# Delta attention: 32x32 blocks on four array positions for the products of the inverse and for level scores 0 to 4

## The chip, the cores and the metric

One core of a Trainium2 chip runs the whole program, all in float32. The metric is the device time of one execution in microseconds, the median of several runs. Every time below that comes from the trace is of one profiled execution.

## What is computed

The reference is a decoder of two layers over 64 sequences of 64 tokens and 256 channels: attention, cross attention and a mixture of experts in each. The attention of the second layer is a gated delta rule over 16 heads, and this is the part that is changed:

```python
x = x + _L1_attn_ref(_layernorm(x, axis=-1), ...)      # 16 heads, key and value width 128

def step(S, inp):                                      # inside _L1_attn_ref, one token of a scan over time
    q_t, k_t, v_t, g_t, b_t = inp
    S = S * jnp.exp(g_t)[..., None]                    # a decay of its own for each key channel
    kv = jnp.einsum('bhk,bhkv->bhv', k_t, S)
    delta = (v_t - kv) * b_t[..., None]
    S = S + k_t[..., None] * delta[..., None, :]
    o_t = jnp.einsum('bhk,bhkv->bhv', q_t * scale, S)
    return (S, o_t)
```

## The kernel before

The program has six phases; the fourth, `delta_attention`, replaces the scan over 64 tokens by matrix work on whole sequences. A unit is one head of a group of eight sequences (`USEQ` = 8, 512 tokens), and there are 128 units. Sequences lie in pairs: j = 0 to 3 counts the pairs, and the two sequences of a pair take partitions 0 to 63 and 64 to 127.

The decayed products of queries and keys are built in six levels (`LEVELS` = 6). At level l a sequence is cut into runs of s = 2^l tokens; the later run of each two is scored against the earlier one. `level_keys` (VectorE) makes the decayed operands `kq` and `ks`, `level_product` (L2911, its matmuls at L2922) multiplies them into a PSUM bank `ps_level`, 8 matmuls a level, one per sequence, with 128x64 stationary and 64 moving columns (32 of queries and 32 of keys). `masked` (VectorE) takes out of that the entries that belong to the level: into `NT` for the keys and into `QT` for the queries.

The inverse of the unit lower triangular matrix of a sequence is then doubled level by level, l = 1 to 5: `product_t` (L2935) makes T = N W for the lower halves, `copy_t` (ScalarE, L2689) brings T to SBUF, `product_x` (L2945) makes X = W T, and `next_w` (VectorE, L2566 to L2571) subtracts it from W and turns W. Each of the two products is 8 matmuls with 64x64 stationary and 64 moving columns; the two sequences of a pair lie on two positions of the array.

Work runs as a software pipeline of six stages, A to F: in one step of the loop the engines work on six units at once, each engine in an order written out by hand (`tensor_step`, `vector_step`, `scalar_step`, `pool_step`), with semaphores between them. A holds the projections (L2857) and the taps of the convolution (ScalarE's first tap L2697); B the silu (L2761), the squares (L2768), the sums over channels (L2871), their turn (L2878, copied at L2709), GpSimd's `features` (L2337 to L2357), their turn (L2883), the hidden layer (L2717), the second layer (L2894) and the two small outputs (L2724); C the decays, the levels and the turned values (L2907); D the inverse; E the outputs (L2961), which wait for ScalarE's copy of `mT` (L2748); F the addition to x. The loop body holds two steps (`at(p + 3, 0)` and `at(p + 3, 1)`); it is passed 61 times, with a written-out prologue of six steps and an epilogue of five. TensorE's order in a step is that of `tensor_step`: the products of one unit's inverse and another's levels stand between the sums, turns and small layers of a third.

Of the kernel before, what the change touches and what calls it, by code (L numbers as in the profile page):

```python
# [14 lines left out]
P = 128  # L15
# [2045 lines left out]
def delta_attention(nc, x_sb, ident, w):  # L2061
    with ExitStack() as ctx:
# [39 lines left out]
        mask_a = mem.sbuf("d_mask_a", [P, LEVELS - 1, 4, HALF])  # L2102
        N0, NT, T = mem.sbuf("d_N0", [P, 2, 4, S]), mem.sbuf("d_NT", [P, LEVELS - 1, 4, S]), mem.sbuf("d_T", [P, 4, S])
        QT, vT, W = two("QT", [P, 4, S]), two("vT", [P, UT]), two("W", [P, 2, 4, S])
# [50 lines left out]
        def lower(ap, s):  # L2155
            return ap.rearrange("p (n two s) -> p n two s", two=2, s=s)[:, :, 0, :]

        def lower_first(ap, s):
            return ap.rearrange("p (n two s) -> p two n s", two=2, s=s)

# [37 lines left out]
        with nc.Block() as block:  # L2198
# [244 lines left out]
            def _(dve):  # L2443
# [22 lines left out]
                first.settle()  # L2466
                dve.wait_ge(sems["masks_ready"], 1)
                nc.vector.memset(all_heads[:, :, NEGA + 1], 0.0).then_inc(sems["heads_ready"], 1)
                dve.wait_ge(sems["heads_ready"], 1)
                dve.wait_ge(sems["g1_ready"], GROUPS)  # L2470

# [169 lines left out]
            def _(act):  # L2641
# [44 lines left out]
                def copy_t(D_, l):  # L2686
                    act.wait_ge(sems["t_ps"], nth(D_, LEVELS - 1, l))
                    wait_count(act, sems["x_ps"], nth(D_, LEVELS - 1, l - 1))
                    nc.scalar.copy(T[:, :, 0:HALF], ps_t.rearrange("p (j n) -> p j n", j=4)[:, :, 0:HALF]).then_inc(sems["t_ready"], 1)  # L2689

# [135 lines left out]
            def _(pe):  # L2826
# [19 lines left out]
                def half_rows(b):  # L2846
                    return slice(b % 2 * S, (b % 2 + 1) * S), b // 2

                def projection(u, j, k):
                    if k == 1:  # L2850
# [59 lines left out]
                def level_product(u, l):  # L2910
                    if l == 0:  # L2911
                        wait_count(pe, sems["filled"], nth(u, LEVELS, 0))
                    elif l == 2:
                        pe.wait_ge(sems["vT_ready"], u.n)
                    elif l == 4:
                        pe.wait_ge(sems["filled"], nth(u, LEVELS, 2))
                    pe.wait_ge(sems["kq_ready"], nth(u, LEVELS, l + 1))
                    stationary = qkv[u.i][:, KEY, :] if l == 0 else ks[:, l - 1, :]
                    for b in range(USEQ):
                        rows, j = half_rows(b)  # L2920
                        at = l % 2 * 4 * S + j * S
                        last = nc.tensor.matmul(ps_level[l // 2 % 2][rows, at:at + S], stationary[:, b * S:(b + 1) * S], kq[:, l, :, b, :], start=True, stop=True)  # L2922
                    last.then_inc(sems["level_ps"], 1)

                def product_t(u, l):
# [5 lines left out]
                    else:  # L2931
                        hold(pe, sems["w_sub"], nth(u, LEVELS - 2, l - 1))
                    for b in range(USEQ):
                        rows, j = half_rows(b)
                        last = nc.tensor.matmul(ps_t[rows, j * S:(j + 1) * S], NT[rows, l - 1, j, :], lower_first(W[i][rows, 0, j, :], 2 ** l), start=True, stop=True)  # L2935
                    last.then_inc(sems["t_ps"], 1)

                def product_x(u, l):
# [3 lines left out]
                    hold(pe, sems["t_ready"], nth(u, LEVELS - 1, l))  # L2942
                    for b in range(USEQ):
                        rows, j = half_rows(b)
                        last = nc.tensor.matmul(ps_x[rows, j * S:(j + 1) * S], W[i][rows, 1, j, :], T[rows, j, :], start=True, stop=True)  # L2945
                    last.then_inc(sems["x_ps"], 1)
# [187 lines left out]
```

## Time and profile before

| | |
|---|---|
| median of 3 runs | 6972.33 us |
| lowest and highest | 6967.33 and 6981.13 us |
| span of the profiled execution | 6964.3 us |
| matmul / weight load busy | 5747.8 / 4031.1 us |
| VectorE / ScalarE / GpSimd busy | 5091.3 / 3753.1 / 3102.7 us |
| the loop of the delta phase, 60 passes after the first | 3764.4 us |

The engines are called PE (matmul), PEld (weight load), DVE (VectorE), ACT (ScalarE), POOL (GpSimd) and SP in the rows. Busy time is the time in which an engine had an instruction in work; the matmul count is twice that of the program, since a float32 matmul runs as two. The granted clock (PEclk) is the share of full speed that TensorE was given.

### The profile page before, as it was taken

How to read it: one execution, taken by the hardware profiler on the slowest of the kernel's cores; microseconds unless marked ns; L12 is line 12 of the kernel's file. 1: busy time of each engine (PE TensorE's matmuls, PEld its weight loads, DVE VectorE, ACT ScalarE, POOL GpSimd, SP SyncE). 2: the span in 40 equal slices, each digit the busy share in tenths (PEclk: the TensorE clock that was granted, in tenths of full speed). 3: DMA queues.
4: the chain of work that ended last, by engine and by line, in shares of the span. 5: the costliest groups of instructions: out<-in, count | busy, mean ns of one | idle time of the engine just before them, and what ended most of it. 6: DMA issues, size and time to landing. Idle time of an engine off the chain costs nothing. (4 is left out here: it accounts for less than half of the span.)

```text
span 6964.3 us, 201035 instructions
## 1 busy us (share of the span) xinstructions
PE 5747.8 (83%) x68832; PEld 4031.1 (58%) x68833; DVE 5091.3 (73%) x11259; ACT 3753.1 (54%) x7483; POOL 3102.7 (45%) x5159
## 2 busy tenths in 40 slices
PE   5878999879377888888888888888888888688584
PEld 4757888645135555555555555655555555577342
DVE  6966777652357888888888888888888888655564
ACT  2324444302146767666666767676666767477121
POOL 2320000130336666666666666666666666400403
PEclk9989999889689999999999999999999999899697
DMA  1000000112300000000000000000000000001213
GB/s 34 0 17 6 5 5 5 43 49 81 86 18 15 13 16 16 13 16 13 16 13 16 13 16 15 14 16 13 16 13 16 13 16 14 10 13 35 100 63 102
DMA packets 137622, 172.75 MB, mean 25 GB/s; under 512 B 29104, under 2 KB 112144, under 8 KB 136720
## 3 DMA queue, kind: packets, MB, share of 16 engines
q1 hardware_dynamic: 125200, 137.43, 6.4%
q0 software_dynamic: 12288, 33.57, 1.5%
q8 instruction: 79, 1.29, 0.1%
q14 instruction: 55, 0.45, 0.0%
HBM read 128.74 MB, written 42.21 MB: 25 GB/s over the span
## 5 line engine op out<-in xcount | busy, mean ns | idle before, releaser
L2519 DVE TENSOR_TENSOR d_kq<-d_qkv,d_pre 128x512 f32<-128x512 f32 x768 | 567.0, 738 | 207.8 <-ACT d_pre L2743 207.8
L2484 DVE SCALAR_TENSOR_TENSOR d_y<-d_ps_kv,d_head,d_y 128x504 f32<-128x504 f32 (+2 forms) x768 | 561.8, 732 | 53.0 <-ACT d_y L2697 34.6
L2857 PE MATMUL d_ps_kv<-d_xnT,d_wqkv 128*128 (+1 forms) x1024 | 545.9, 659 | 38.4 <-issue 16.6
L1589 POOL MEMSET m_earlier<- 128x64 f32 x2 | 0.3, 152 | 1262.9 <-POOLq L3084 1262.9
L2945 PE MATMUL d_ps_tx<-d_T,d_W 64*64 64x64 f32 x10240 | 447.8, 228 | 107.1 <-ACT d_T L2689 107.1
L2945 PEld LDWEIGHTS d_ps_tx<-d_T,d_W 64*64 64x64 f32 x10240 | 365.9, 138 | 189.1 <-issue 160.1
L2935 PEld LDWEIGHTS d_ps_tx<-d_W,d_NT 64*64 64x64 f32 x10240 | 349.6, 134 | 208.5 <-issue 206.2
L2345 POOL TENSOR_TENSOR d_roots<-d_radicand,d_power 128x20 f32<-128x20 f32 x128 | 459.3, 3588 | 10.0
L2922 PE MATMUL d_ps_level<-d_kq,d_ks 128*64 128x64 f32 x10240 | 441.4, 229 | 0.7 <-ACT d_vT L2660 0.7
L2935 PE MATMUL d_ps_tx<-d_W,d_NT 64*64 64x64 f32 x10240 | 437.8, 225 | 2.7 <-DVE d_W L2566 2.7
L2689 ACT COPY d_T<-d_ps_tx 128x128 f32<-128x128 f32 x640 | 169.8, 265 | 458.3 <-PE d_ps_tx L2935 455.3
L1629 POOL DMA_INDIRECT m_xn<-m_rows_out,m_homes x128 | 121.3, 947 | 596.1 <-DMA m_rows_out<-m_ye 557.7
L2922 PEld LDWEIGHTS d_ps_level<-d_kq,d_ks 128*64 128x64 f32 x10240 | 352.8, 138 | 53.8 <-ACT d_vT L2660 0.8
L2337 POOL TENSOR_TENSOR d_radicand<-d_st,d_stat_eps 128x12 f32<-128x12 f32 x128 | 58.6, 458 | 729.0 <-ACT d_st L2709 729.0
L2566 DVE TENSOR_TENSOR d_W<-d_W,d_ps_tx 128x128 f32<-128x128 f32 x512 | 150.3, 293 | 266.6 <-PE d_ps_tx L2945 263.9
L2961 PE MATMUL d_ps_do<-d_mT,d_vT 128*128 128x128 f32 x1024 | 150.3, 292 | 206.2 <-ACT d_mT L2748 206.2
L2857 PEld LDWEIGHTS d_ps_kv<-d_xnT,d_wqkv 128*128 128x128 f32 x1024 | 187.5, 204 | 202.1 <-issue 172.6
L2528 DVE TENSOR_TENSOR d_pre<-d_pre 128x256 f32<-128x256 f32 x640 | 274.6, 429 | 24.0
L2484 DVE SCALAR_TENSOR_TENSOR d_y<-d_ps_q,d_head,d_y 128x504 f32<-128x504 f32 (+2 forms) x384 | 276.5, 720 | 17.8 <-ACT d_y L2697 8.7
L2871 PE MATMUL d_ps_m<-d_prods,d_pick 128*32 128x512 f32 x2048 | 248.0, 601 | 48.2 <-ACT d_prods L2768 28.8
L2713 ACT COPY d_featT<-d_ps_m 16x128 f32<-16x128 f32 x128 | 32.5, 254 | 468.4 <-PE d_ps_m L2883 468.4
L1983 PE MATMUL m_ps<-m_wgu,m_xgT 128*128 x576 | 253.7, 564 | 26.6 <-issue 13.2
(461 smaller groups left out, 16669.7 us busy)
## 6 DMA issues: line engine op xcount, KB each, us to landing
d_wqkv<-in_d_wqkv SPq DMA_DIRECT2D x128, 384.0 KB, 3.1
m_xg<-m_rows_in SPq DMA_DIRECT2D x144, 128.0 KB, 2.0
m_rows_out<-m_ye SPq DMA_DIRECT2D x144, 128.0 KB, 1.7
b_ctx<-in_ctx SPq DMA_DIRECT2D x64, 128.0 KB, 2.0
d_wg<-in_d_wg SPq DMA_DIRECT2D x128, 64.0 KB, 2.6
x_sb<-in_x SPq DMA_DIRECT2D x8, 512.0 KB, 7.5
m_wgu<-in_m_wgu SPq DMA_DIRECT2D x2, 2048.0 KB
out<-x_sb SPq DMA_DIRECT2D x8, 512.0 KB, 3.5
```

The source lines that it names most:

```text
L1983: last = nc.tensor.matmul(bank[2 + i][:, 0:F2], xgT[i][:, k, :], wgu[:, k, bass.ds(off, F2)], start=(k == 0), stop=(k == KT - 1))
L2345: nc.gpsimd.tensor_tensor(root[:, :, F_L2:F_L2 + 5], radicand[:, :, :], power[:, :, :], ALU.pow).then_inc(sems["feat_ready"], 1)
L2484: ins = nc.vector.scalar_tensor_tensor(out3, in3, head[A.i][:, tap:tap + 1], out3, ALU.mult, ALU.add)
L2519: nc.vector.tensor_tensor(dst, src, by, ALU.mult).then_inc(sems["kq_ready"], 1)
L2528: step(nc.vector.tensor_tensor(upper(pre[:, :], s), upper(pre[:, :], s), total, ALU.mult))
L2566: nc.vector.tensor_tensor(left, left, less.rearrange("p j (n s) -> p j n s", s=s), ALU.subtract).then_inc(sems["w_sub"], 1)
L2689: nc.scalar.copy(T[:, :, 0:HALF], ps_t.rearrange("p (j n) -> p j n", j=4)[:, :, 0:HALF]).then_inc(sems["t_ready"], 1)
L2857: last = nc.tensor.matmul(ps_qkv[j], wqkv[u.i][:, j, kt, :], xnT[:, kt, tokens(u)], start=(kt == 0), stop=(kt == KT - 1))
L2871: last = nc.tensor.matmul(ps_m[c * COLS:(c + 1) * COLS, :], pick[:, 1 - r:1 - r + COLS], prods[:, m, :], start=(r == 0), stop=(r == 1), ti ...
L2922: last = nc.tensor.matmul(ps_level[l // 2 % 2][rows, at:at + S], stationary[:, b * S:(b + 1) * S], kq[:, l, :, b, :], start=True, stop=True)
L2935: last = nc.tensor.matmul(ps_t[rows, j * S:(j + 1) * S], NT[rows, l - 1, j, :], lower_first(W[i][rows, 0, j, :], 2 ** l), start=True, stop ...
L2945: last = nc.tensor.matmul(ps_x[rows, j * S:(j + 1) * S], W[i][rows, 1, j, :], T[rows, j, :], start=True, stop=True)
```

## The change

A product on 64 rows and 64 columns becomes products on the 32x32 blocks that are not zero or not needed, and four matmuls with 32 stationary columns stand on four array positions where two with 64 stood on two. For `product_t` and `product_x` a block is 32 rows by 32 columns with 32 moving columns (only the lower halves, `lower`, are multiplied); at level 5 `product_t` takes the block off the diagonal (`r ^ 1`). For levels 0 to 4 the 64 tokens of a sequence are two halves that don't meet, so each matmul has 128 rows, 32 columns and 2 x 16 moving columns. Level 5 stays as it was. `T` is half as wide. Since parts of the bank `ps_level[0]` are no longer written, it is set to zero once on VectorE, for which that engine's wait for `g1_ready` comes earlier.

```diff
-        ..., T = ..., mem.sbuf("d_T", [P, 4, S])
+        ..., T = ..., mem.sbuf("d_T", [P, 4, HALF])
...
                 dve.wait_ge(sems["masks_ready"], 1)
+                dve.wait_ge(sems["g1_ready"], GROUPS)
+                nc.vector.memset(ps_level[0], 0.0)
                 nc.vector.memset(all_heads[:, :, NEGA + 1], 0.0).then_inc(sems["heads_ready"], 1)
                 dve.wait_ge(sems["heads_ready"], 1)
-                dve.wait_ge(sems["g1_ready"], GROUPS)
...
-                    nc.scalar.copy(T[:, :, 0:HALF], ps_t.rearrange("p (j n) -> p j n", j=4)[:, :, 0:HALF]).then_inc(sems["t_ready"], 1)
+                    nc.scalar.copy(T[:, :, :], ps_t.rearrange("p (j n) -> p j n", j=4)[:, :, 0:HALF]).then_inc(sems["t_ready"], 1)
...
+                def quarter(r):
+                    return slice(r * HALF, (r + 1) * HALF)
+
...
-                    for b in range(USEQ):
-                        rows, j = half_rows(b)
+                    for j in range(4):
                         at = l % 2 * 4 * S + j * S
-                        last = nc.tensor.matmul(ps_level[l // 2 % 2][rows, at:at + S], stationary[:, b * S:(b + 1) * S], kq[:, l, :, b, :], start=True, stop=True)
+                        if l < LEVELS - 1:
+                            for r in range(4):
+                                b, part = 2 * j + r // 2, slice(r % 2 * (HALF // 2), (r % 2 + 1) * (HALF // 2))
+                                scores = ps_level[l // 2 % 2][quarter(r), at:at + S].rearrange("p (m n) -> p m n", m=2)
+                                last = nc.tensor.matmul(scores[:, :, part], stationary[:, j * P + r * HALF:j * P + (r + 1) * HALF], kq[:, l, :, b, part], start=True, stop=True)
+                        else:
+                            for b in (2 * j, 2 * j + 1):
+                                rows, _ = half_rows(b)
+                                last = nc.tensor.matmul(ps_level[l // 2 % 2][rows, at:at + S], stationary[:, b * S:(b + 1) * S], kq[:, l, :, b, :], start=True, stop=True)
...
-                    for b in range(USEQ):
-                        rows, j = half_rows(b)
-                        last = nc.tensor.matmul(ps_t[rows, j * S:(j + 1) * S], NT[rows, l - 1, j, :], lower_first(W[i][rows, 0, j, :], 2 ** l), start=True, stop=True)
+                    for j in range(4):
+                        for r in range(4):
+                            rows, to = quarter(r), r ^ 1 if l == LEVELS - 1 else r
+                            last = nc.tensor.matmul(ps_t[quarter(to), j * S:j * S + HALF], NT[rows, l - 1, j, quarter(to % 2)], lower(W[i][rows, 0, j, :], 2 ** l), start=True, stop=True)
...
-                    for b in range(USEQ):
-                        rows, j = half_rows(b)
-                        last = nc.tensor.matmul(ps_x[rows, j * S:(j + 1) * S], W[i][rows, 1, j, :], T[rows, j, :], start=True, stop=True)
+                    for j in range(4):
+                        for r in range(4):
+                            rows = quarter(r)
+                            last = nc.tensor.matmul(ps_x[rows, j * S:j * S + HALF], W[i][rows, 1, j, quarter(r % 2)], T[rows, j, :], start=True, stop=True)
```

`HALF` is 32, `S` is 64 and `P` is 128.

## Rows read from the trace of the kernel before

**Rows 1.** Windows: from:to in us, length, then busy us (instructions) by engine
```profile
core 0: us, PE busy (x) PEld busy (x) DVE busy (x) ACT busy (x) POOL busy (x), PEclk, DMA share, GB/s
2143.00:2205.26 62.26, 55.60 (x685) 36.20 (x684) 50.12 (x111) 39.05 (x80) 37.83 (x63) 0.96 0.06 16
2205.26:2267.53 62.27, 54.97 (x702) 36.35 (x704) 52.12 (x121) 43.20 (x87) 41.73 (x75) 1.00 0.05 15
2205.26:5969.62 3764.36, 3339.05 (x41884) 2203.20 (x41885) 3130.45 (x7201) 2592.61 (x5161) 2504.23 (x4440) 0.99 0.05 14
```
**Rows 2.** Timeline of ACT in one step: start us, length us, line, operation [idle before]
```profile
3190.96 0.61 ACT L2768 ACTIVATE d_prods<-d_qkv 128x512 f32<-128x512 f32 x1
...
3195.73 0.18 ACT L2709 COPY d_st<-d_ps_m 128x32 f32<-128x32 f32 x1 [0.90 <-PE d_ps_m L2878]
...
3208.09 0.27 ACT L2689 COPY d_T<-d_ps_tx 128x128 f32<-128x128 f32 x1 [0.20 <-PE d_ps_tx L2935]
...
3213.11 0.67 ACT L2697 ACTIVATE d_y<-d_ps_kv,d_head 128x512 f32<-128x512 f32 x1
```
**Rows 3.** Timeline of PE in the same step and the start of the next
```profile
3191.68 1.92 PE L2871 MATMUL d_ps_m<-d_prods,d_pick 128*32 128x512 f32 x16 [0.49 <-issue]
3193.53 0.69 PE L2922 MATMUL d_ps_level<-d_kq,d_qkv 128*64 128x64 f32 x16
...
3195.06 0.64 PE L2878 MATMUL d_ps_m<-ident,d_sumsT 128*128 128x128 f32 x4
3195.62 0.68 PE L2935 MATMUL d_ps_tx<-d_W,d_NT 64*64 64x64 f32 x16
3196.24 0.69 PE L2922 MATMUL d_ps_level<-d_kq,d_ks 128*64 128x64 f32 x16
...
3207.37 0.68 PE L2935 MATMUL d_ps_tx<-d_W,d_NT 64*64 64x64 f32 x16
...
3209.62 1.98 PE L2857 MATMUL d_ps_kv<-d_xnT,d_wqkv 128*128 x4
...
3216.87 1.13 PE L2961 MATMUL d_ps_do<-d_mT,d_vT 128*128 128x128 f32 x8 [1.54 <-ACT d_mT L2748]
```
**Rows 4.** Timeline of POOL in the same step
```profile
3196.06 0.60 POOL L2337 TENSOR_TENSOR d_radicand<-d_st,d_stat_eps 128x12 f32<-128x12 f32 x1 [5.62 <-ACT d_st L2709]
...
3203.43 0.20 POOL L2357 TENSOR_TENSOR d_roots<-d_unity,d_cosine 128x4 f32<-128x4 f32 x1
```
**Rows 5.** Groups of PE by form, whole span: count | busy us, mean ns | idle before
```profile
L2945 PE MATMUL d_ps_tx<-d_T,d_W 64*64 64x64 f32 x10240 | 447.8, 228 | 107.1 <-ACT d_T L2689 107.1
...
L1008 PE MATMUL b_ps_b<-b_pT_self,b_vblk 128*32 128x64 f32 x2048 | 36.1, 224 | 0.0
```
**Rows 6.** The page's DMA queues, whole span: packets, MB, share of 16 engines
```profile
q8 instruction: 79, 1.29, 0.1%
```
**Rows 7.** DMA view of the first pass of the loop (2143 to 2206 us)
```profile
q8 instruction: 5, 0.08, 0.6%
```
**Rows 8.** DMA view of the later passes, all that moved; issues: KB, us to landing
```profile
q1 hardware_dynamic: 34272, 54.28, 4.8%
...
d_wqkv<-in_d_wqkv SPq DMA_DIRECT2D x118, 384.0 KB, 3.1
d_wg<-in_d_wg SPq DMA_DIRECT2D x120, 64.0 KB, 2.6
```
**Rows 9.** The line of the loop, PE's sequencer: duration ns min/median/max
```profile
L2145 PEldq COMPARE_BRANCH  x61: 76/211/214, 2205.3 to 5969.6; - x61
```
**Rows 10.** Windows of PE alone, from the outputs on, in two steps
```profile
3028.00:3031.50 3.50, 3.42 (x25) 0.54 0.00 0
3185.80:3189.30 3.50, 3.49 (x28) 1.00 0.00 0
```
**Rows 11.** Timeline of PE: outputs of other steps
```profile
3028.08 1.87 PE L2961 MATMUL d_ps_do<-d_mT,d_vT 128*128 128x128 f32 x8 [1.59 <-ACT d_mT L2748]
...
3185.81 1.13 PE L2961 MATMUL d_ps_do<-d_mT,d_vT 128*128 128x128 f32 x8 [1.74 <-ACT d_mT L2748]
```

More of the change, by code:

```diff
@@ L2102, in delta_attention @@
         mask_a = mem.sbuf("d_mask_a", [P, LEVELS - 1, 4, HALF])
-        N0, NT, T = mem.sbuf("d_N0", [P, 2, 4, S]), mem.sbuf("d_NT", [P, LEVELS - 1, 4, S]), mem.sbuf("d_T", [P, 4, S])
+        N0, NT, T = mem.sbuf("d_N0", [P, 2, 4, S]), mem.sbuf("d_NT", [P, LEVELS - 1, 4, S]), mem.sbuf("d_T", [P, 4, HALF])
         QT, vT, W = two("QT", [P, 4, S]), two("vT", [P, UT]), two("W", [P, 2, 4, S])
@@ L2156, in lower @@
             return ap.rearrange("p (n two s) -> p n two s", two=2, s=s)[:, :, 0, :]
-        def lower_first(ap, s):
-            return ap.rearrange("p (n two s) -> p two n s", two=2, s=s)
         def nth(u, per, k):
```

## The prediction

> **What bounds the kernel now.** I read the page first: TensorE (PE) is the busiest engine, and the pipelined loop fills 3764 of the 6964 us [rows 1]. An average names no bound, so I then read one unit's step on each engine in order of time. Two rows of the windows view frame it: an undisturbed pass of the loop (two units) takes 62.27 us, the mean pass 62.74 (3764.36 / 60) [rows 1].
>
> In such a step the work that is never early runs over three engines. ScalarE (ACT) works without a gap from the copy of T (3208.09) to the squares of the next step; one step earlier that ends at 3190.96 + 0.61 = 3191.57 [rows 2]. PE's sums start right after it, at 3191.68, and behind them on PE's in-order queue stand level product 0 and the turn of the sums, 3195.06 [rows 3]. ACT copies that at 3195.73 [rows 2], POOL makes the features from 3196.06, the last at 3203.43 [rows 4], then PE turns them, ACT makes the hidden layer, and PE the second layer and behind it, at 3207.37, product T of level 5 [rows 3]; ACT copies that T at 3208.09, after 0.20 idle [rows 2]. The circle closes.
>
> Of the 15 products per unit that change, only two lie on it: **level product 0** and **product T of level 5**. The rest stand beside POOL (3196 to 3203.6), or in front of PE's idle 1.54 us before the outputs, where PE waits for ACT's copy of mT [rows 3].
>
> **The products, part by part.** Each is now 8 matmuls, which the trace shows as 16 (float32 runs in two passes), with a weight load each. It becomes 16, shown as 32. One takes 0.62 us from its first matmul to the next group's (3195.62 to 3196.24) [rows 3]; long averages are 43 to 44 ns per matmul (447.8 us / 10240) [rows 5]. That 32 narrow matmuls on four positions cost less has a near row: another phase runs 128x32 weights with 64 moving columns on four positions at 17.6 ns each (36.1 / 2048) [rows 5]. At that pace a product costs 32 x 17.6 = 0.56 us; but here the moving side is halved too. If four positions pass a round in half the time that two take now, 0.62 less some 0.15 of start and drain gives 0.24 + 0.15 = 0.38 us. I take 0.38, a saving of **0.23 us** (bounds 0.05 to 0.28), since the stream is half as long as in the nearest row.
>
> The Trainium skill speaks against this: TensorEngine Tiling (Array Packing), section Instruction Overhead, says that a matmul has some 60 cycles of overhead on trn2 and that a tiling factor shouldn't be taken from a dimension already small; at 25 ns by that figure the product would cost 0.80 us, 0.18 more than now. The 17.6 ns of rows 5 disagree, measured at four positions.
>
> On the path: level 0 gives 0.23, and T of level 5 gives 0.23 (0.20 of it is ACT's idle before the copy): **0.46 us a step, 0.92 a pass**. The other 13 cost and give nothing while covered: those between turned sums and turned features by POOL's 7.6 us, T and X of level 1 by ACT's work before mT, X of level 4 by ACT's table load and hidden layer. DVE's subtractions come earlier with them; DVE isn't on the circle.
>
> **Small edits.** The copy of T moves the same 128x128 elements; a contiguous target gives nothing. The memset of a PSUM bank on DVE runs once, and the wait for g1 is moved ahead of the semaphore that POOL and PE wait for; both together at most 1 us, once, most of it behind ACT's g1 copies. I count zero.
>
> **The part that isn't in the diff: code.** PE runs 41884 matmuls and as many weight loads in 60 passes, 698 of each a pass [rows 1]. The change adds (16 - 8) x 2 x 15 = 240 of each per unit, 480 a pass: 1178 of each, 2356 instructions for 1396, plus the same waits. Instructions come by DMA: PE's queue brought 79 blocks, 1.29 MB, so 16.3 KB each; PE's share of the first pass through the loop was five, for 1369 matrix instructions, so a block holds some 270; and in the 60 later passes the loop fetched none [rows 1, 6 to 8]. So the buffer holds this loop, some 6 blocks. The new loop is some 9.5 blocks, and no row shows that such a loop stays in. If not, the jump back finds its first block overwritten, and PE stands until it has come, once a pass. I forecast that.
>
> The Trainium skill, Runtime: NRT & Kernel Launch, section Instruction fetch mechanics, gives PE 128 KiB for 2048 instructions in blocks of 16 KiB, and says that a taken branch to a block that isn't held forces a fetch before execution goes on. The trace agrees on the block; no run here shows the size or the miss.
>
> **Price of the miss.** The jump back now takes 211 ns, 76 where it isn't taken [rows 9]. A miss is nowhere in the trace. Lower bound 1.2 us, a block's packet alone (0.6% of 16 engines' 63 us, over five) [rows 7]. Loads of 64 KB and 384 KB land 2.6 and 3.1 us after their issue [rows 8]; upper bound 3.8, the smaller load's time and a second block. I take **2.6**, the row nearest in size that holds the whole way from request to landing.
>
> What it delays: PE's next work is projection KEY, 3209.62 to 3211.60; ACT's first tap needs it at 3213.11, 1.51 later [rows 2, 3]. ACT is then 0.23 earlier by T of level 5, so the slack is 1.28. PE will have stood 2.6 us and more. After 1.59 us idle in front of the outputs the clock fell in the step shown: granted 0.54 of full over 3.5 us, half speed (1.2 for 2.4 GHz), and the outputs took 1.87 for 1.13 us [rows 10, 11]. KEY behind a longer idle would lose up to its own 1.85 us; I take 1.4, because part of the slow stretch passes before KEY starts (bounds 0 and 1.85). Queued behind ACT's first tap are the decay logs, mT and the squares, so the whole circle shifts by 2.6 + 1.4 - 1.28 = **2.72 us a pass**. The idle 1.54 before the outputs then closes in that step; DVE's errors shift with KEY, and POOL's decays behind them keep pace with ACT.
>
> **Sum.** 2.72 - 0.92 = 1.80 us a pass, times 60 = 108 us. On the profiled span: 6964.3 + 108 = 7072; the median of runs stands 8.0 above the span, so **7080 us**, 1.5% slower. With 3.8 and 1.85 it would be 60 x (4.37 - 0.92) = 207, so 7179; with 2.0 and 0.9, 60 x (1.62 - 0.92) = 42, so 7014; with 1.2 and no fall of the clock the slack covers all, which is rival A. Own range 7010 to 7160.
>
> **Rivals.**
> *A. The loop stays in the buffer (or a miss costs under about 1.3 us, which the slack covers).* For it: no fetch in 60 passes now, and nothing shows where the buffer ends. Then 60 x 0.92 = 55 us are won: 6917. Against that, the clock: today it costs 60 x (62.74 - 62.27) = 28 us, by drops after PE's idle [rows 1, 10]. PE grows idler by 13 x 0.23 = 3 us a step in the covered places; if drops double, 28 are lost: 6945. I take 6930. It decides for faster as long as the miss stays below 1.28 + 0.92 less what the clock takes.
> *B. Four positions don't quicken the products* (the pace stays 17.6 ns, saving 0.05 each), with the miss. For it: 17.6 is the quickest pace in any row. Then a pass gains 0.2 and the slack is 1.46: 60 x (2.54 - 0.2) = 140, so 7112. That the change doesn't do what it says is this rival.
> *C. The miss costs nothing, but the clock falls wherever PE is now idler*: each step at half speed in the outputs and projections. A disturbed step costs about 0.9 us (1.87 for 1.13 on the outputs and more on X of level 1 and the projections, less the 0.49 by which PE waits before the sums); with every step disturbed 60 x (1.8 - 0.47 - 0.92) = 25, so 6997.
>
> **How the numbers follow.** Forecast 0.68, A 0.19, B 0.08, C 0.05. The buffer's size is the one thing not shown, and growth from 6 blocks to over 9 is large, hence A's low chance. Runs of this kernel tell about 0.2% (14 us) from no change. Faster: most of A, 0.15. Same: the edge of A, C's low side and a cheap miss, 0.08. Slower: 0.77. The range 6930 to 7150 takes in A's value and most of the forecast's own range.
>
> **What would show it.** Block fetches in every pass of the loop, about 10 on PE's queue, and PE idle for 2 to 3.5 us once every second step ahead of projection KEY, with ACT idle before the first tap of KEY: the miss. No fetches in the loop: rival A. Group starts 0.38 us apart: the products' price; 0.56: rival B. The clock below 1 in KEY: the clock's term. One of the two steps of a pass, 31.06 us from outputs to outputs in the step shown [rows 3, 11], should grow by over 2 us, the other not. A loop that still fits makes the prediction wrong in sign.

## The result, and the profile after

| | before | after |
|---|---|---|
| median | 6973.77 us (4 runs, 6967.33 to 6981.13) | 7571.74 us (4 runs, 7564.52 to 7595.38) |
| ratio | | 1.0864, interval 1.0851 to 1.0878 |
| span of the profiled execution | 6964.3 us | 7568.6 us |
| blocks of code on PE's queue, whole program | 79 [rows 6] | 754 |

The change makes the kernel 598 us slower, 8.6%. The sign was forecast, the size was not: 7080 us, with a range up to 7150.

The loop carries nearly the whole loss. This row of the windows view is the 60 passes of the changed kernel, with the columns of rows 1 (length, busy time and count of each engine, granted clock, DMA share, GB/s):

```profile
2211.20:6569.97 4358.77, 3513.43 (x70704) 2207.39 (x70693) 3247.39 (x7201) 2605.35 (x5161) 2638.75 (x4440) 0.80 0.05 15
```

A pass takes 4358.77 / 60 = 72.65 us; before it was 62.74. That is 9.91 more, times 60 = 594 of the 604 us by which the span grew. The clock is the surprise: 0.80 over the whole loop, against 0.99 [rows 1]. TensorE's matmuls are counted as x70704 for x41884; both are the 60 passes.

Two rows of the kernel after show the part that was forecast. The first is from the DMA view between 2300 and 6500 us (queue, packets, MB, share), where rows 8 have no instruction queue at all; the second is the loop's jump, with its shortest, median and longest time, to be set beside rows 9:

```profile
q8 instruction: 637, 10.44, 1.1%
L2145 PEldq COMPARE_BRANCH  x61: 83/3579/3955, 2211.2 to 6570.0; - x61
```

4200 us hold 57.8 passes, so 637 blocks are 11.0 a pass. The jump back, 211 ns before, now takes 3.58 us in the median. The loop body doesn't stay in PE's buffer, and PE waits at every jump.

PE's timeline shows what follows (start, duration, instruction, idle before it and what ended that):

```profile
3152.83 3.78 PE L2858 MATMUL d_ps_kv<-d_xnT,d_wqkv 128*128 x4 [3.81 <-issue]
...
3175.21 2.07 PE L2993 MATMUL d_ps_out<-d_wo,d_oT 128*128 x4 [1.40 <-DVE d_oT L2585]
3177.21 0.65 PE L2944 MATMUL d_ps_tx<-d_W,d_NT 32*32 32x32 f32 x32
...
3188.35 3.78 PE L2858 MATMUL d_ps_kv<-d_xnT,d_wqkv 128*128 x4
...
3194.62 0.45 PE L2944 MATMUL d_ps_tx<-d_W,d_NT 32*32 32x32 f32 x32
3195.01 0.66 PE L2908 MATMUL d_ps_level<-ident,d_qkv 128*128 128x128 f32 x4
...
3209.89 2.07 PE L2993 MATMUL d_ps_out<-d_wo,d_oT 128*128 x4 [1.98 <-DVE d_oT L2585]
```

The reader is to see four things. PE stands 3.81 us ahead of projection KEY, and KEY then takes 3.78 us for 1.98 [rows 3]: half clock. KEY takes 3.78 us again at 3188.35, with nothing idle before it and no jump: both steps of a pass run slowly. A product group at full clock is followed 0.39 us later by the next group (3194.62 to 3195.01), so the products did become as quick as forecast. And a new wait has come up, on VectorE's gated output ahead of the first output projection (1.40 and 1.98 us); from there on PE runs at half clock, 2.07 us for the projection's 1.13. The next two rows show the first output projection of the kernel before, which doesn't wait, and the changed kernel's windows row for the 14 us behind the second wait, with a granted clock of 0.50:

```profile
3198.49 1.13 PE L2983 MATMUL d_ps_out<-d_wo,d_oT 128*128 x4
3209.90:3224.00 14.10, 13.38 (x293) 10.12 (x293) 10.37 (x23) 5.95 (x15) 7.81 (x18) 0.50 0.02 3
```

So there were two candidates for the 9.9 us: the missed jump with what it delays, and a clock that falls without it, because the quicker products leave TensorE idle.

### The profile page after: what moved, and what is told of

It reads as the page before. It is cut to its first block and busy times, and to the rows that moved or that the text cites. A ratio compares the mean times of both kernels' runs of the same rounds, so it can differ in the third digit from the quotient of the medians.

```text
span 7568.6 us, 262475 instructions
## 1 busy us (share of the span) xinstructions
PE 5924.5 (78%) x99552; PEld 4030.8 (53%) x99553; DVE 5212.1 (69%) x11260; ACT 3765.7 (50%) x7483; POOL 3239.2 (43%) x5159
## 5 line engine op out<-in xcount | busy, mean ns | idle before, releaser
L2858 PE MATMUL d_ps_kv<-d_xnT,d_wqkv 128*128 (+1 forms) x1024 | 720.4, 842 | 337.8 <-issue 234.3
L2955 PE MATMUL d_ps_tx<-d_T,d_W 32*32 32x32 f32 x20480 | 342.4, 211 | 168.9 <-ACT d_T L2687 168.8
L2489 DVE TENSOR_TENSOR d_prods<-d_ps_q,d_qkv 128x512 f32<-128x512 f32 x128 | 88.5, 692 | 526.8 <-PE d_ps_q L2863 526.8
L2385 POOL TENSOR_TENSOR d_sumsT<-d_sumsT,d_z 128x512 f32<-128x512 f32 x128 | 163.4, 1277 | 672.0 <-DVE d_sumsT L2500 672.0
L2955 PEld LDWEIGHTS d_ps_tx<-d_T,d_W 32*32 32x32 f32 x20480 | 272.9, 123 | 265.3 <-issue 239.6
L2944 PEld LDWEIGHTS d_ps_tx<-d_W,d_NT 32*32 32x32 f32 x20480 | 264.6, 124 | 270.6 <-issue 268.3
L2993 PE MATMUL d_ps_out<-d_wo,d_oT 128*128 (+1 forms) x512 | 224.1, 582 | 209.6 <-DVE d_oT L2585 209.4
L2522 DVE TENSOR_TENSOR d_suf<-d_suf,d_pre 128x256 f32<-128x256 f32 x640 | 363.5, 568 | 0.0
L2944 PE MATMUL d_ps_tx<-d_W,d_NT 32*32 32x32 f32 x20480 | 341.1, 212 | 2.4 <-DVE d_W L2564 2.0
L2695 ACT ACTIVATE d_y<-d_ps_kv,d_head 128x512 f32<-128x512 f32 x256 | 176.2, 688 | 279.9 <-PE d_ps_kv L2858 279.8
```

The source lines that it names most:

```text
L2522: step(nc.vector.tensor_tensor(lower(suf[:, :], s), lower(suf[:, :], s), total, ALU.mult))
L2695: nc.scalar.activation(y[:, j, :], ps_qkv[j], ACT.Copy, scale=head[A.i][:, tap:tap + 1]).then_inc(sems["tap_ready"], 1)
L2858: last = nc.tensor.matmul(ps_qkv[j], wqkv[u.i][:, j, kt, :], xnT[:, kt, tokens(u)], start=(kt == 0), stop=(kt == KT - 1))
L2944: last = nc.tensor.matmul(ps_t[quarter(to), j * S:j * S + HALF], NT[rows, l - 1, j, quarter(to % 2)], lower(W[i][rows, 0, j, :], 2 ** l), ...
L2955: last = nc.tensor.matmul(ps_x[rows, j * S:j * S + HALF], W[i][rows, 1, j, quarter(r % 2)], T[rows, j, :], start=True, stop=True)
L2993: last = nc.tensor.matmul(dst[:, j * D:(j + 1) * D], oT[:, at:at + P], wo[:, E.h, :], start=True, stop=True)
```

## The experiments

**Separating the two.** The first run writes TensorE's passes out, so that there is no jump. (Only TensorE's loop is written out; the other engines keep theirs.) This edit and those below are shortened, and their comments are added here.

```diff
-            with eng.Fori(0, UNITS // 2 - 3) as p:
-                at(p + 3, 0)
-                at(p + 3, 1)
+            for q in range(3, UNITS // 2):      # TensorE only
+                at(q, 0)
+                at(q, 1)
```

> The changed kernel, with TensorE's loop over the passes written out: the same matmuls in the same order, but no jump back, so no jump can miss. Theory M (the missed jump, some 3.6 us once a pass, and what it delays, make the 9.9 us a pass): the loss goes away and what is left is the gain on the circle, so 6900 to 7000 us, and the granted clock over the passes comes back to 0.95 or more. Theory K (the quicker products leave TensorE with less to do, its clock falls to half, and that makes the 9.9 us; the jump is a small part): 7350 to 7550 us, the clock about 0.80. A time between says that both count, in the ratio in which it divides 6930 and 7570. Blocks of code must now be fetched in order, about 10 a pass; if that stalls too, the time doesn't fall although no jump is left, and TensorE's idle time put down to issue would show where.

Measured: 7294.87 us, ratio 1.0451 [1.0419, 1.0483]. The row of the windows view between 2300 and 5900 us:

```profile
2300.00:5900.00 3600.00, 3099.83 (x62409) 1987.52 (x62401) 2849.45 (x6360) 2302.00 (x4558) 2325.66 (x3919) 0.80 0.05 16
```

Without a jump 277 us are gone and 321 remain, at an unchanged clock of 0.80. Both theories hold a part.

Three more runs look at each cause alone. A loop body of two passes in the kernel before (`at(p * 2 + 4 + m, i)` for m in 0, 1) misses half as often, with the products untouched:

> The kernel before with its products untouched, but TensorE's loop body made of two passes instead of one (30 rounds of some 3028 instructions instead of 60 of some 1514). The body is then longer than that of the changed kernel, so the jump back should miss 30 times; the products, and with them TensorE's load, stay. Theory M: a miss costs 10.8 us (9.9 a pass and the 0.9 gained on the circle), so 30 x 10.8 = 325 us more, 7300 us. Theory K: only the jump's own 3.6 us less a slack of 1.5 us, 30 x 2.1 = 63 us more, 7035 us; the clock stays near 0.98. If the jump doesn't miss here, the time stays and no blocks are fetched in the passes.

Measured: 7113.0 us, 1.0198 [1.0181, 1.0215]. Its jump, between 2300 and 5900 us:

```profile
L2148 PEldq COMPARE_BRANCH  x28: 3307/3482/3783, 2334.6 to 5850.6; - x28
```

Every jump misses. 139 us over 30 misses are 4.6 us each, between the two theories: more than the 2.1 us of the jump with its slack, less than 10.8.

The opposite case is the kernel before with shorter products and no more code:

```diff
-ps_t[rows, j * S:(j + 1) * S], NT[rows, l - 1, j, :], lower_first(W[i][rows, 0, j, :], 2 ** l)
+ps_t[rows, j * S:j * S + HALF], NT[rows, l - 1, j, :], lower(W[i][rows, 0, j, :], 2 ** l)
-ps_x[rows, j * S:(j + 1) * S], W[i][rows, 1, j, :], T[rows, j, :]
+ps_x[rows, j * S:j * S + HALF], W[i][rows, 1, j, :], T[rows, j, 0:HALF]
```

> The kernel before with products T and X still from 64x64 blocks on two positions, but only 32 moving columns each instead of 64 (the second half of each is never read): as many instructions as before, no growth of the code, and 10 of 15 products quicker by about a third. Level products untouched. Theory M: no miss, so no loss; T of level 5 on the circle gives 0.1 to 0.2 us a step, 12 to 24 us in all, 6945 to 6970 us, the clock above 0.95. Theory K: TensorE gets idler by about the same work as in the change for 10 of its 15 products, so the clock falls and the time rises, by 2/3 of 600 us at most, 7150 to 7370 us.

Measured: 7114 and 7115 us in two runs, 7249 and 7277 in two others (median 7181.92). The profiled execution is one of the two short ones. First the windows row of the kernel before, then that of this run:

```profile
2300.00:5900.00 3600.00, 3193.12 (x40025) 2106.33 (x40024) 2993.04 (x6888) 2478.80 (x4932) 2395.28 (x4242) 0.99 0.05 15
2300.00:5900.00 3600.00, 3290.31 (x38758) 2159.23 (x38756) 2997.80 (x6662) 2397.80 (x4773) 2444.93 (x4108) 0.92 0.05 14
```

But for the memset and the moved wait, which it has from the change, the program does nothing but less work on TensorE, and it is 140 us slower in its shortest runs. PE's busy time goes up, 3290 us for 3193 in the same stretch, and the granted clock is 0.92 for 0.99: part of the work runs at half clock. That is theory K, without any code growth.

The two products of the prediction's circle alone:

> Only level product 0 and product T of level 5, the two on the circle, are made from 32x32 blocks on four positions; the other 13 stay at 64 on two. TensorE's body grows from some 1514 to some 1642 instructions. Theory M: if this body still fits, no miss, and the circle gains 0.46 us a step, 60 x 0.92 = 55 us, so 6917 us; if it doesn't fit, the whole loss of a miss, about 7500 us. Theory K: little changes in TensorE's load, so a small gain or loss, 6917 to 7000 us.

Measured: 7020.57 us, 1.0068 [1.0051, 1.0085], with no block fetched between 2300 and 6000 us. Not the 55 us won, but 47 lost; the clock was 0.97.

**Is it the load, and does writing out cost by itself?** The next runs answer both. The written-out changed kernel gets its 64 moving columns back in T and X, the second half of them unread:

```diff
-ps_x[rows, j * S:j * S + HALF], W[i][rows, 1, j, quarter(r % 2)], T[rows, j, :]   # T 32 wide
+ps_x[rows, j * S:(j + 1) * S], W[i][rows, 1, j, quarter(r % 2)], T[rows, j, :]    # T 64 wide, zeros behind
```

> The changed kernel with the loop written out as in the first run of this study (7295 us, no jump back), and in products T and X 64 moving columns again in place of 32, the second half of them read by nobody: the same number of matmuls, on the same four positions, with the same blocks, only each one longer. Theory K (the quicker products leave TensorE too little to do and the clock falls): more work gives a shorter time, the granted clock over the passes rises from 0.80 to 0.93 or more, and the time falls to 6950 to 7080 us. Theory S (the loss that stays without the jump comes from fetching the written-out code, or from the narrow blocks themselves, not from the load): the clock stays near 0.80 and the time near 7295 us or above, since every product is now longer.

Measured: 6960.0 us, 0.9989 [0.9979, 0.9998]:

```profile
2300.00:5900.00 3600.00, 3052.81 (x67787) 1973.68 (x67791) 2994.07 (x6906) 2492.01 (x4957) 2418.12 (x4260) 0.98 0.06 17
```

Longer matmuls, in the same number and order, take 335 us off the time, and the clock comes back from 0.80 to 0.98. Theory S is out.

> The kernel before with TensorE's loop over the passes written out and nothing else: its code, some 6 blocks a pass, now has to be fetched in order all the time. This is the control for the written-out form. If fetching in order is hidden: 6960 to 6985 us, same clock as before (0.988 over the passes). Theory S (fetching costs): some 6 blocks a pass against 10 in the written-out changed kernel, so 0.6 of the 320 us that the latter lost, 7100 to 7200 us.

Measured: 6988.31 us, 1.0027 [1.0016, 1.0037]. Writing out costs 0.27%, 18 us; no large part of what the first run had left.

A filler of two unread matmuls ahead of the outputs, on a PSUM bank that is free there:

```diff
+if C and E:
+    wait_count(pe, sems["filled"], nth(C, LEVELS, 0))
+    for m in range(2):
+        nc.tensor.matmul(ps_level[0][:, 0:4 * S], wsv[:, :], xnT[:, 0, 0:4 * S], start=True, stop=True)
 if E:
     outputs(E)
```

> The kernel before with two matmuls added per step that nobody reads (128x128 weights, 256 moving columns each, some 1.0 us together), in TensorE's idle time of 1.4 to 1.7 us ahead of the outputs, where its clock falls in some steps. Theory K: the idle time shrinks to 0.4 to 0.6 us, the clock stays at 1.00 through the passes, every pass takes about the 62.1 to 62.3 us of an undisturbed one instead of 62.74 on average, and the time falls by 60 x 0.5 = 30 us, 6935 to 6950 us. If the clock's falls cost nothing on the path: 6972 us, same. If the filler comes into the way of the outputs (their operand ready sooner than TensorE is done): 120 steps x up to 0.5 us, up to 7030 us.

Measured: 6955.76 us, 0.9982 [0.9971, 0.9993], with the clock at 1.00 in the same stretch. Half of what was expected, but of that sign: 2 x 120 useless matmuls make the kernel before a little faster.

> Level product 0 and T of level 5 alone on four positions (7020 us by itself), with the same filler of some 1.0 us ahead of the outputs. In the kernel without the filler the undisturbed step takes 31.0 us and the mean one 31.72, and the clock over its passes is 0.968. Theory K: with the clock at 1.00 every step takes 31.0 us, so 120 x 0.72 = 86 us less, 6935 us, no better than the kernel before with the same filler, because GpSimd's features, which now meet VectorE at another moment, take 0.5 us longer and eat the 0.46 us that the two products give. The theory of the prediction (the two products give 0.46 us a step): 120 x 0.46 = 55 us under the kernel before with the filler, 6885 us. If the loss of the two products alone isn't one of the clock: 7020 us.

Measured: 6977.24 us, 1.0006 [0.9997, 1.0016]: 21 us slower than the same filler without the quick products, at a clock of 0.99. Neither theory's number was met; the prediction's gain of 55 us is absent. The timelines of PE and ACT show where it goes. First the filler on the kernel before, then on the circle's two products:

```profile
3026.38 1.92 PE L2871 MATMUL d_ps_m<-d_prods,d_pick 128*32 128x512 f32 x16 [0.44 <-ACT d_prods L2768]
3029.77 0.63 PE L2878 MATMUL d_ps_m<-ident,d_sumsT 128*128 128x128 f32 x4
3038.74 0.27 PE L2883 MATMUL d_ps_m<-ident,d_roots 128*16 128x128 f32 x1 [0.24 <-POOL d_roots L2357]
3043.05 0.27 ACT L2689 COPY d_T<-d_ps_tx 128x128 f32<-128x128 f32 x1 [0.20 <-PE d_ps_tx L2935]
3056.97 0.61 ACT L2768 ACTIVATE d_prods<-d_qkv 128x512 f32<-128x512 f32 x1
```

```profile
3033.28 1.92 PE L2875 MATMUL d_ps_m<-d_prods,d_pick 128*32 128x512 f32 x16 [0.44 <-ACT d_prods L2769]
3036.34 0.64 PE L2882 MATMUL d_ps_m<-ident,d_sumsT 128*128 128x128 f32 x4
3045.82 0.27 PE L2887 MATMUL d_ps_m<-ident,d_roots 128*16 128x128 f32 x1 [0.24 <-POOL d_roots L2357]
3049.93 0.27 ACT L2690 COPY d_T<-d_ps_tx 128x128 f32<-128x128 f32 x1
3063.86 0.61 ACT L2769 ACTIVATE d_prods<-d_qkv 128x512 f32<-128x512 f32 x1
```

Sums to turned sums: 3.39 us, then 3.06. Level product 0 gives 0.33, more than the 0.23 booked. From the turned features to ACT's copy of the T of level 5: 4.31 us, then 4.11, since the copy's idle 0.20 is gone; ACT's squares at the end of its chain come 18.23 us, then 18.04, behind the turned features. So T of level 5 gives its 0.2 too. But from the turned sums to the turned features it is 8.97 us, then 9.48: GpSimd takes 0.51 longer, and that takes back what both products give. Over the steps between 2300 and 5900 us it is 8.84 us in the mean, then 9.45.

**Sizes.** The next runs put prices on the two parts.

> Only the level products 0 to 4 are made from 32x32 blocks on four positions; T and X stay 64 wide on two. TensorE's loop body grows from some 1514 to some 1834 instructions. Theory of the load (the clock falls where the products' ends leave TensorE idle; in the run with 64 moving columns, which also had the quick level products, it stayed at 0.984 over the passes): 6940 to 6990 us, clock over the passes 0.95 or more, no block fetched in the passes. If a body of 1834 doesn't fit, some 8 blocks are fetched a pass and it takes 7100 us or more. If the level products by themselves bring the clock down: 7050 to 7250 us without a fetch.

Measured: 7022.15 us in the median, 1.0083 [1.0057, 1.011], runs from 6978 to 7056. In the profiled execution, the shortest, the jump between 2250 and 6000 us was

```profile
L2145 PEldq COMPARE_BRANCH  x60: 83/211/4931, 2262.2 to 5972.2; - x60
```

so nearly all jumps were short, but three took 4.70 to 4.93 us. A body of some 1834 instructions is at the edge. Whether more misses made the longer runs isn't settled: only one execution has a profile.

> The level products alone on four positions, with the filler ahead of the outputs of the run before this study's last but one (two matmuls, some 1.0 us, read by nobody), which held the clock at 1.00 in the kernel before. If the clock holds here too, every step takes the 30.8 to 31.0 us that undisturbed steps took with quick level products and long T and X, so 120 x 0.2 to 0.4 us less than the kernel before with the filler (6956 us): 6910 to 6935 us. If GpSimd's features take as much longer as level product 0 comes sooner: 6950 to 6960 us. If the clock falls in another place: 6980 us and more.

Measured: 6969.72 us, 0.9996 [0.9985, 1.0007]. Nothing is won; by the expectation's own terms it lies between GpSimd's longer features and a clock that falls elsewhere (0.99 in the stretch). Its body is longer than the last one by the filler's 16 instructions, and yet its profiled execution fetched no block between 2300 and 5900 us, with jumps of 0.22 us. So at this length the count alone doesn't tell whether a jump misses.

> The changed kernel in its loop, with 64 moving columns again in T and X: the code of the changed kernel, instruction for instruction, and its jump back, but the load that kept the clock up in the written-out form (6960 us). The difference to that is the missed jump alone, at a good clock. The prediction's price: 2.72 us a pass, 60 x 2.72 = 163 us, 7123 us. The price that the two runs with a missed jump gave (277 us between the changed kernel and its written-out form; 139 us for 30 misses of the two-pass loop): 4.6 us a miss, 277 us, 7237 us. If the lower clock after the miss spreads here too, 7300 us or more.

Measured: 7299.08 us, 1.0457 [1.0436, 1.0478]. Against the written-out form that is 339 us, 5.65 a pass. The prediction's 2.72 is less than half of that, and 4.6 is too small too. PE's timeline of one pass shows why the jump's cost doesn't end with KEY:

```profile
3030.74 3.44 PE L2861 MATMUL d_ps_kv<-d_xnT,d_wqkv 128*128 x4 [3.53 <-issue]
...
3038.00 1.13 PE L2974 MATMUL d_ps_do<-d_mT,d_vT 128*128 128x128 f32 x8
...
3063.05 1.98 PE L2861 MATMUL d_ps_kv<-d_xnT,d_wqkv 128*128 x4
...
3070.53 1.13 PE L2974 MATMUL d_ps_do<-d_mT,d_vT 128*128 128x128 f32 x8 [1.79 <-ACT d_mT L2749]
...
3072.20 3.60 PE L2861 MATMUL d_ps_kv<-d_xnT,d_wqkv 128*128 x4
```

In the step behind the miss the idle time ahead of the outputs closes, as forecast. In the other step it is 1.79 us, and projection VALUE behind it (3072.20) runs at half clock, 3.60 for 1.98. Between 2300 and 5900 us a step, taken from the start of its sums to that of the next, lasts 35.60 us in the mean with the jump in it and 32.69 without; in the written-out form it lasts 31.25. So the step with the jump loses 4.35 us and the other one 1.44.

> Products T of all levels and X of levels 1 to 3 from 32x32 blocks on four positions, each with 64 moving columns, so that the load stays; X of levels 4 and 5 and all level products as before. TensorE's loop body is then some 2026 instructions, between the 1642 that fetched nothing and the 2474 that fetched some 11 blocks a pass. If it fits: no block in the passes, 6960 to 6990 us. If it doesn't: 8 or more blocks a pass and 7100 to 7240 us.

Measured: 7265.29 us, 1.0415 [1.0397, 1.0432], and between 2300 and 6000 us on its queue:

```profile
q8 instruction: 494, 8.09, 0.9%
```

A body of some 2026 instructions doesn't fit. With 64 moving columns in the narrow products its loss, 291 us, is put down to the jump.

**What is behind the missing gain, and behind the clock.** If GpSimd's features lose to VectorE what level product 0 gives, then a shorter VectorE must let the gain appear. Both runs cut the running products of the decays to their first block and have the filler:

```diff
-nc.vector.tensor_tensor(lower(suf[:, :], s), lower(suf[:, :], s), total, ALU.mult)
+nc.vector.tensor_tensor(lower(suf[:, :], s)[:, 0:1, :], lower(suf[:, :], s)[:, 0:1, :], total[:, 0:1, :], ALU.mult)   # upper(pre) likewise
```

> The kernel before with the filler, and the running products of the decays on VectorE (two a level, 0.42 us each, levels 0 to 4) cut to their first block: work is left out here, so the result is another one; the order and the waits stay. VectorE has up to 10 x 0.35 = 3.5 us less a step, and GpSimd's features meet it less. This is the base for the next run. If VectorE's own chain sets the step: 120 x 1 us or more gone, below 6840 us. If the circle over ScalarE, TensorE and GpSimd sets it, only what GpSimd's features gain by meeting VectorE less: 120 x 0.3 to 0.6 us, 6885 to 6920 us.

> The same cut of VectorE's running products (the same work left out) with level product 0 and T of level 5 on four positions, and the filler. To be read against the run before. If GpSimd's features lost to VectorE what the two products gave, then with VectorE shorter the gain appears: 120 x 0.33 to 0.46 us, 40 to 55 us less than the run before. If VectorE's chain sets the step: no difference (within 15 us).

Measured: 6917.95 us (6917.09 to 6919.33) without the quick products, 6900.38 us (6895.93 to 6901.28) with them. Work is left out in both, so only the difference counts: 17.6 us, for the 40 to 55 expected. The turns, first without and then with the quick products (the starts of two steps of the latter, and the windows row of the second):

```profile
3044.74 1.92 PE L2871 MATMUL d_ps_m<-d_prods,d_pick 128*32 128x512 f32 x16 [0.49 <-issue]
3048.13 0.63 PE L2878 MATMUL d_ps_m<-ident,d_sumsT 128*128 128x128 f32 x4
3056.65 0.28 PE L2883 MATMUL d_ps_m<-ident,d_roots 128*16 128x128 f32 x1
```

```profile
3011.13 1.92 PE L2875 MATMUL d_ps_m<-d_prods,d_pick 128*32 128x512 f32 x16 [0.60 <-ACT d_prods L2769]
...
3041.54 1.92 PE L2875 MATMUL d_ps_m<-d_prods,d_pick 128*32 128x512 f32 x16 [0.49 <-issue]
3044.59 0.63 PE L2882 MATMUL d_ps_m<-ident,d_sumsT 128*128 128x128 f32 x4
3053.12 0.28 PE L2887 MATMUL d_ps_m<-ident,d_roots 128*16 128x128 f32 x1
3041.54:3072.56 31.02, 28.92 (x386) 19.70 (x386) 24.15 (x59) 21.68 (x44) 20.68 (x37) 0.94 0.05 15
```

The features now take 8.52 and 8.53 us, the same with both, and level product 0 keeps its 0.34 (3.39 and 3.05). One step with the quick products takes 30.41 us; without them the mean step takes 30.87. That is 0.46 less, what the prediction forecast for a step. The next step takes 31.02: there the clock falls again (0.94 in that step; 0.97 over the stretch between 2300 and 5900 us, 1.00 without the quick products) and takes most of the gain back. So the circle is as the prediction drew it, and two things ate its gain: the meeting of GpSimd and VectorE, and the clock.

For the clock there was still a second reading. In the changed kernel VectorE itself comes late, since it meets GpSimd's addition to x, and in the run with 64 columns that lateness was gone too. Two runs leave the products short and VectorE where it is, and only fill PE's idle time ahead of the first output projection:

```diff
 pe.wait_ge(sems["o_summed"], E.n)
+for m in range(3):
+    nc.tensor.matmul(ps_out[:, 0:4 * S], wsv[:, :], xnT[:, 0, 0:4 * S], start=True, stop=True)
```

> The written-out changed kernel with its 32 moving columns (7295 us, clock 0.80 over the passes), and three matmuls that nobody reads (128x128 weights, 256 moving columns, some 1.5 us together) in front of the first output projection, where TensorE stands 1.1 us a step on average waiting for VectorE's gated output. Products and VectorE stay as they are. If it is TensorE's thin load that lowers the clock: the clock over the passes rises to 0.88 or more and the time falls to 7000 to 7150 us, although work is added on TensorE. If it is VectorE's lateness by itself: no gain, 7280 us or more, up to 120 x 0.5 us more where the filler comes into the way.

> The same with the filler of some 1.0 us ahead of the outputs as well. If the load decides: clock 0.93 or more, 6960 to 7080 us, less than with one filler. If VectorE's lateness decides: 7280 us or more.

Measured: 7060.14 us, 1.0132 [1.0115, 1.0149], with one filler, and 7051.78, 1.0117 [1.0101, 1.0134], with both. Two rows of the run with one filler, of the windows view and of the groups by line (busy us and mean ns, then idle us before them), between 2300 and 5900 us:

```profile
2300.00:5900.00 3600.00, 3111.86 (x66788) 1995.21 (x66792) 3004.43 (x6743) 2440.66 (x4840) 2453.83 (x4162) 0.92 0.06 17
L2310 POOL TENSOR_TENSOR x_sb<-x_sb,d_oT 128x512 f32 x113 | 175.5, 1553 | 0.0
```

GpSimd's addition still takes 1553 ns, as in the written-out changed kernel without the filler, so it meets VectorE as before; the products are still short. But with PE kept at work ahead of the projection the clock rises from 0.80 to 0.92 and 235 us are gone: the load decides over these. The second filler adds nothing clear, 8 us and a clock of 0.93.

**A version that beats both.** The written-out changed kernel with 64 columns, and the filler ahead of the outputs:

> The changed kernel written out, with 64 moving columns in T and X (6960 us by itself), and the filler of some 1.0 us ahead of the outputs. Undisturbed steps of the former take 30.83 us against a mean of 31.25, and its clock falls now only around the outputs. If the filler holds the clock there: every step 30.9 to 31.0 us, 120 x 0.3 = 36 us less, 6925 us, the best of all here. If steps are short only where one before was disturbed: 6945 to 6960 us, the same as the kernel before with the filler (6956 us).

Measured: 6951.88 us, 0.9975 [0.9966, 0.9985]. It beats the kernel before by 0.25%, short of the 6925 us of a whole gain. The kernel before with the filler alone (6955.76) does nearly as well, without four positions and without a longer program.

## Why the prediction was wrong

Four runs make a square of the two causes, medians in us:

| | 32 moving columns (the change) | 64 moving columns |
|---|---|---|
| loop, the jump misses | 7572 | 7299 |
| written out | 7295 | 6960 |

Along a column the missed jump costs 277 or 339 us, along a row the thin products 273 or 335. From the best corner, 14 us under the kernel before, each alone costs 339 and 335, which makes 674, but both together 612; less the 14 that is the 598 of the result. So 62 us of the two overlap. The trace shows where: with 64 columns the jump also stretches the step that it doesn't stand in (32.69 us for 31.25), with 32 columns it doesn't (33.72 us in the changed kernel, 33.97 written out). That fits a step that the low clock has stretched already.

**The products' price** was right: 0.39 us from group to group at full clock, 0.38 forecast. Rival B (0.56) falls. So does the 0.80 us that the prediction worked out for it from the Trainium skill (TensorEngine Tiling (Array Packing), section Instruction Overhead), with 25 ns of overhead for each of 32 matmuls in a row: here 32 matmuls on four positions take 0.39 us, 12 ns each.

**The code** was right, and rival A falls: PE fetches some 11 blocks a pass, and every jump misses. The Trainium skill (Runtime: NRT & Kernel Launch, section Instruction fetch mechanics) gives PE room for 2048 instructions; here a body of some 2026 missed every time and one of some 1834 in three of 60 jumps, so the measurement puts the usable room lower. The same section's advice to write loops out holds here only where a body doesn't fit: in the kernel before, which fits, it cost 0.27%.

**The miss** was mis-sized. The stall is 3.58 us in the median where 2.6 was taken, from the row of the 64 KB load; the upper bound of 3.8 was near. KEY's loss is 3.78 - 1.98 = 1.80 where 1.4 was taken. With the measured terms the prediction's own sum is 3.58 + 1.80 - 1.28 = 4.10 a pass, 246 us, near the 277 and short of the 339. (With its upper bounds the prediction reached 7179 us, and yet its range ended below that.) What is left of the 339 comes from the other step of the pass, which was forecast not to grow: 1.44 us, 86 us in 60 passes. There the clock falls behind PE's idle time ahead of the outputs.

**The step that failed most** is the sentence that the other 13 products cost and give nothing while covered. The cover is PE's own work, and it held the clock up: taking half of the moving columns out of T and X, 10 of the 15 products, cost 273 to 335 us, about half the result. (The level products alone didn't bring it down: with T and X long the clock stayed at 0.98 to 0.99.) At half clock the cover also fails on the path. The features' turn stands behind these products on PE. In the kernel before it starts 0.15 us after GpSimd's last feature, in the changed kernel 2.10 us after it in the mean. The rows show the turn of the kernel before, whose last feature stands in [rows 4], and then the last feature and its turn in the changed kernel:

```profile
3203.78 0.27 PE L2883 MATMUL d_ps_m<-ident,d_roots 128*16 128x128 f32 x1
```

```profile
3179.51 0.20 POOL L2354 TENSOR_TENSOR d_roots<-d_unity,d_cosine 128x4 f32<-128x4 f32 x1
3182.00 0.28 PE L2884 MATMUL d_ps_m<-ident,d_roots 128*16 128x128 f32 x1
```

Rival C named the clock and got its size wrong. It priced a disturbed step at 0.9 us, from one fall around the outputs, and set nearly all of that against other terms. In the trace the half clock takes in the output projection (2.07 for 1.13 us), the products behind it (0.65 for 0.45) and KEY (3.78 for 1.98), and the written-out form loses 335 / 120 = 2.8 us a step by it. That half of the moving columns of every T and X were read by nobody stood in the code; that they held the clock up, the experiments had to show.

**The circle** was read rightly: level product 0 gives 0.33 us and T of level 5 gives 0.20, for 0.23 each. What the prediction missed is that GpSimd's features grew by 0.51, since they now run beside other instructions of VectorE; with VectorE's products cut short they didn't grow, and an undisturbed step gained the 0.46 us forecast. The prediction said that VectorE isn't on the circle; it is, through GpSimd's slower instructions.

The memset and the moved wait, booked at nothing, weren't tried by themselves; the written-out form with 64 columns has both and lies under the kernel before, which leaves no room for a sizeable cost of theirs.

What stays open: how the loss by the clock splits between PE's shorter products and its longer wait for VectorE. The filler shows that load in that wait is enough to win 235 of the 335 us; no run kept VectorE early with short products.

## What to carry to other kernels

Count the instructions of a loop body before splitting matmuls: a body that outgrows the buffer pays a stall at every jump back, here 3.6 us, and more behind it. Work that a profile shows as hidden can still hold TensorE's clock; before shortening it, look at what the engine does between its waits, and price half clock over all that follows. Before booking a gain on a chain over several engines, check what each link will then run beside: a link that starts earlier can become slower by as much.

## What the runs showed of the hardware

- A jump whose target isn't held took 3.3 to 4.0 us in all the runs where it missed each time, for bodies of some 2026 to 3028 instructions, and 4.7 to 4.9 in the three misses of the body of some 1834; 0.21 to 0.22 where the code is held. Code fetched in order cost 0.27%.
- The granted clock answers to work that nobody reads: two unread matmuls a step brought it from 0.99 to 1.00, three from 0.80 to 0.92, and 32 more columns in each T and X from 0.80 to 0.98.
- GpSimd's addition to x and VectorE's products of the decays slow each other down when they meet. In the run with the cut decays and the quick products the same small product takes 0.15 us at 3040.98, when the addition is over, and 1.22 us at 3071.68, beside an addition of 1.72 us for 1.26. In the changed kernel, between 2300 and 5900 us, the addition takes 1600 ns in the mean and the products of the decays 574:

```profile
L2305 POOL TENSOR_TENSOR x_sb<-x_sb,d_oT 128x512 f32 x99 | 158.4, 1600 | 0.0
L2522 DVE TENSOR_TENSOR d_suf<-d_suf,d_pre 128x256 f32<-128x256 f32 x495 | 284.2, 574 | 0.0
```

The same two in the kernel before take 1276 and 419:

```profile
L2308 POOL TENSOR_TENSOR x_sb<-x_sb,d_oT 128x512 f32 x115 | 146.8, 1276 | 0.0
L2524 DVE TENSOR_TENSOR d_suf<-d_suf,d_pre 128x256 f32<-128x256 f32 x575 | 240.7, 419 | 0.0
```
